# Two node tiles to a PSUM bank in the first of sixteen graph hops

## The edit

In hop 0, while the groups are made, fourteen tiles are summed instead of seven, two in each bank: tile t below 14 goes to bank t // 2, at column 0 or 192. Only the tile at column 0 sets the start flag. Each pair is reported when its second tile has its last product. The eleven other tiles follow whole; each waits until the pair in its bank has been read. The idle products ahead of a later group go from 55 to 8. The last loop over groups (hop 16) is as before, and the readers take their addresses from `result`.

```diff
+WAVE = 2 * HB
...
+        def place(hop, t):
+            if hop == 0 and t < WAVE:
+                return t // 2, t % 2 * 2 * F
+            return (hop * T + t) % HB, 0
+
+        def result(hop, t, half):
+            bank, at_col = place(hop, t)
+            return ps[0:P, bank, at_col + half * F:at_col + (half + 1) * F]
...
                 def product(hop, t, k):
-                    return pe.matmul(ps[:, (hop * T + t) % HB, 0:2 * F], at[:, k, t * P:t * P + 128], u[hop % 2][:, k, :],
-                                     start=(k == 0), stop=(k == T - 1), skip_group_check=True)
-
-                for hop in range(count + 1):
-                    by_group = HB if hop in (0, count) else 0
+                    bank, at_col = place(hop, t)
+                    return pe.matmul(ps[:, bank, at_col:at_col + 2 * F], at[:, k, t * P:t * P + 128], u[hop % 2][:, k, :],
+                                     start=(k == 0 and at_col == 0), stop=(k == T - 1), skip_group_check=True)
+
+                def wave():
+                    for g in range(NG):
+                        stay_warm(pe, idle, c["ident16"], 8 if g else 280)
+                        pe.wait_ge(s_u, g * G + G)
+                        for t in range(WAVE):
+                            if g == 0 and t < HB:
+                                pe.wait_ge(s_w, t + 1)
+                            for k in range(g * G, g * G + G):
+                                last = product(0, t, k)
+                            if g == NG - 1 and t % 2:
+                                last.then_inc(s_pe, 2)
+                    for t in range(WAVE, T):
+                        pe.wait_ge(s_w, min(t + 1, HB + 2 * (t - WAVE) + 2))
+                        for k in range(T):
+                            last = product(0, t, k)
+                        last.then_inc(s_pe, 1)
+
+                wave()
+                for hop in range(1, count + 1):
+                    by_group = HB if hop == count else 0
                     for g in range(NG if by_group else 0):
-                        if hop == 0:
-                            stay_warm(pe, idle, c["ident16"], 55 if g else 280)
                         pe.wait_ge(s_u, hop * T + g * G + G)
...
-                        act.activation(clo[:, b, :], ps[0:P, b, F:2 * F], ACT.Copy,
+                        act.activation(clo[:, b, :], result(hop, t, 1), ACT.Copy,
...
-                        v.scalar_tensor_tensor(uf[:, t, :], ps[0:P, b, 0:F], (cf if hop < count else cf_next)[:, t:t + 1],
+                        v.scalar_tensor_tensor(uf[:, t, :], result(hop, t, 0), (cf if hop < count else cf_next)[:, t:t + 1],
```

## What the kernel has to compute

```python
deg_inv_sqrt = where(deg > 0, rsqrt(max(deg, 1e-30)), 0)
norm = (deg_inv_sqrt[row] * deg_inv_sqrt[col])[:, None]
h = x
for _ in range(16):
    h_neighbors = segment_sum(norm * h[row], col, num_segments=N)
    h = 0.9 * h_neighbors + 0.1 * x
x = layernorm(x + h)
```

## Baseline

| | |
|---|---|
| median of 3 runs (lowest to highest) | 2062.03 us (2052.7 to 2751.44) |
| profiled execution: its time, its span | 2053.45 us, 2051.6 us |
| mean granted TensorE clock | 0.984 |
| TensorE products busy | 1953.0 us, 95% of the span |
| VectorE, ScalarE, GpSimd busy | 1275.5, 670.6, 731.1 us |

### Its profile

How to read it: one execution, slowest core, us unless ns; L and a number is a source line. 1 busy time by engine, 2 the same in 40 slices (tenths; PEclk the granted TensorE clock), 3 DMA queues, 4 the chain that set the end, 5 groups by cost and what they waited for, 6 DMA issues and landing times. The chain is left out here.

```text
span 2051.6 us, 57846 instructions
## 1 busy us (share of the span) xinstructions
PE 1953.0 (95%) x23792; PEld 1912.1 (93%) x23792; DVE 1275.5 (62%) x3489; ACT 670.6 (33%) x1919; POOL 731.1 (36%) x757
## 2 busy tenths in 40 slices
PE   4689899999998999999989999999999999999998
PEld 3579899999997999999989999999999999999988
DVE  8955688888884788888875444444444444445545
ACT  6843422222222222222223233323332333334334
POOL 2467377777776677777770000000000000000000
PEclk9899999999998999999999999999999999999999
DMA  3045456666665666666650000000000000000001
GB/s 84 1 121 150 132 147 172 171 172 172 168 170 139 155 174 170 170 173 171 169 151 2 2 2 2 2 1 2 2 2 2 2 2 2 1 2 2 2 2 25
DMA packets 153148, 163.61 MB, mean 80 GB/s; under 512 B 43697, under 2 KB 141612, under 8 KB 152885
## 3 DMA queue, kind: packets, MB, share of 16 engines
q1 hardware_dynamic: 100493, 83.89, 15.5%
q0 software_dynamic: 20464, 32.18, 8.5%
q10 hardware_dynamic: 31928, 43.84, 6.0%
HBM read 100.90 MB, written 58.89 MB: 78 GB/s over the span
## 5 line engine op out<-in xcount | busy, mean ns | idle before, releaser
L1381 POOL DMA_INDIRECT conv_rows<-messages,idx_all x572 | 555.5, 971 | 215.6 <-issue 148.5
L1431 PE MATMUL c_taken<-rows,conv_hot 125*128 125x192 f16 x6500 | 570.0, 246 | 0.9 <-DVE conv_hot L1498 0.8
L1431 PEld LDWEIGHTS c_taken<-rows,conv_hot 125*128 125x128 f16 x6500 | 534.1, 98 | 1.7 <-DVE conv_hot L1498 1.7
L1671 PE MATMUL l_ps<-rows,counts 125*128 125x192 f16 x5625 | 466.2, 246 | 4.4 <-DVE rows L1750 4.4
L1671 PEld LDWEIGHTS l_ps<-rows,counts 125*128 125x128 f16 x5625 | 464.0, 98 | 5.0 <-DVE rows L1750 5.0
L1498 DVE TENSOR_SCALAR conv_hot<-head_offset_srcs 125x640 f16<-125x640 f16 x1300 | 377.3, 347 | 92.3 <-PE c_taken L1431 83.8
L1671 PE MATMUL l_ps<-conv_rows,counts 125*128 125x192 f16 x5000 | 413.8, 246 | 0.0
L1671 PEld LDWEIGHTS l_ps<-conv_rows,counts 125*128 125x128 f16 x5000 | 412.6, 98 | 0.0
L1779 DVE SCALAR_TENSOR_TENSOR l_uf<-l_ps,l_cf,l_wide 125x96 f32<-125x96 f32 x400 | 127.1, 318 | 328.4 <-ACT l_wide L1717 328.3
L1508 DVE TENSOR_TENSOR_SCAN c_scanned<-c_mask,c_scanned,c_msg 96x512 f32<-96x512 bf16 x208 | 265.0, 1274 | 35.2 <-PE c_msg L1420 28.2
L1717 ACT ACTIVATE l_wide<-l_ps,l_cl 125x96 f32<-125x96 f32 x400 | 135.9, 340 | 302.6 <-PE l_ps L1671 296.0
(11 more groups left out here) (295 smaller groups left out, 1802.0 us busy)
## 6 DMA issues: line engine op xcount, KB each, us to landing
running_max<-c_back ACTq DMA_DIRECT2D x208, 192.0 KB
c_attr<-attr_halves SPq DMA_DIRECT2D x412, 64.0 KB
c_mask<-segment_mask SPq DMA_DIRECT2D x206, 96.0 KB
conv_rows<-messages,idx_all POOLq DMA_INDIRECT x572
head_srcs<-sources SPq DMA_DIRECT2D x50, 160.0 KB
l0a_raw<-in_ea_t SPq DMA_DIRECT2D x50, 132.8 KB
attr_halves<-l0a_hi SPq DMA_DIRECT2D x50, 66.4 KB, 2.0
attr_halves<-l0a_lo SPq DMA_DIRECT2D x50, 66.4 KB, 2.1
```

What stands on the lines that cost most here:

```text
L1381: pool.indirect_dma_start(out=gat[:, i % 2, j, :], out_offset=None, in_=c["y_d"], in_offset=bass.IndirectOffsetOnAxis(ap=idx_all[:, i * IT ...
L1431: return pe.matmul(acc[:, (NB * i + j // 2) % ACCS, j % 2 * (2 * F):(j % 2 + 1) * (2 * F)], hot[:, slot + k, j * ET:(j + 1) * ET], y[:, t, :],
L1671: return pe.matmul(ps[:, (hop * T + t) % HB, 0:2 * F], at[:, k, t * P:t * P + 128], u[hop % 2][:, k, :], start=(k == 0), stop=(k == T - 1) ...
```

## Measured

Change in run time: -0.58%.

| | before | changed |
|---|---|---|
| median (lowest to highest) | 2062.03 us (2052.7 to 2751.44) | 2045.78 us (2043.17 to 2053.86) |
| profiled execution: span | 2051.6 us | 2049.1 us |
| TensorE products | 23792, busy 1953.0 us | 23604, busy 1943.1 us |

The ratio of the times is 0.9942, 95% interval 0.9923 to 0.9961: 0.58% faster, about 12 us (8 to 16). It leaves out the one slow run of the kernel before (2751.44 us) and is not the quotient of the two medians, which would be 0.9921.

What follows compares the result with a forecast made beforehand. TensorE was taken to bound the kernel where the change acts. Hop 1 11.0 us earlier less a 1.2 us stall nets 9.8 us; from 2053.45 and 2062.03 that gives 2043.7 and 2052.2, predicted 2047 us, range 2038 to 2056.

Steps and rivals of the forecast that it cites:

- the predicted 9.8 us: Net gain over the kernel: hop 1 begins 11.0 us earlier, less a stall of about 1.2 us; half a per cent.
- Where the time is bound: From the last group to hop 1, TensorE runs without a gap: 485 products in 40.0 us, 82.5 ns each.
- That a doubled group still fits: Between groups in hop 0: 70 products and 8 idle ones take 6.2 us against starts about 7.3 us apart.
- What is given back: In hop 1 at tile 24: stored at 1131.4 but wanted at 1130.2, a stall of about 1.2 us.
- The later first tile: After the last group's start: first tile comes 0.41 us later, after ten products, not five; VectorE starts about 1101.3 us.
- The clock as the way to the other side: Wave and hop run partly at half clock, adding up to 20 us, about 2073 us; chance of slower 0.02.

## Review

### Why the prediction was right

Predicted were 2047 us (2038 to 2056); measured were 2045.78 us, a ratio of 0.9942 (0.9923 to 0.9961), about 12 us (8 to 16).

The main cause: the change moves 140 of the first hop's products from behind the last group of the state, where TensorE sets the end, into the time in which TensorE had waited for the state or run idle products. Hop 1 begins 55.48 us after the first group's first product where it was 66.48, 11.00 us sooner. 1.07 us of it is given back at once in hop 1, and the other 9.93 us stand unchanged at the end of hop 16 (883.79 us against 893.72). The measured 8 to 16 us contain them. The executions' mean granted clock varies, and time with it; a line of time against clock, fitted to all 47 executions of the kernel before, the changed one and two partial versions, gives the changed kernel 9.8 us (give or take 2.2, 95%) less at equal clock, an estimate close to the predicted 9.8 us. The kernel before is there by 19 later executions, with a median of 2056.09 us; the changed kernel was not run again beside them.

That the absolute time came within about 1 us of 2047 us is partly luck. The prediction set that number between 2043.7 and 2052.2 us, its 9.8 us taken from the profiled execution and from the median of the kernel before, and the two sets of executions of the kernel before have medians 6 us apart (2062.03 and 2056.09 us). What was foretold is the difference.

- **Where the time is bound: right.** The prediction had TensorE set the end from the last group on. There it ran without a gap, before and after, at 82.5 ns a product; 485 products became 345 there, 140 x 0.0825 = 11.55 us, less the 0.5 us by which the last group itself began later, counted from the first (27.01 us against 26.47).
- **That a doubled group still fits: right.** The prediction set 70 products and 8 idle ones, 6.2 us, against the 7.3 us from one group to the next. The trace has 0.88 us of idle time ahead of the second and the third group, and none from there on.
- **Where the 11.0 us come from.** TensorE stood waiting for a state only ahead of the first three groups. The 70 products moved into the first two of them are worth 70 x 0.0825 = 5.8 us. From the third group on TensorE has no gap, before or after, since the states of the fourth and fifth group follow the third's by 4.0 and another 0.8 us; there 70 more products take the place of 94 idle ones, and taking out the idle ones (94 x 0.056) is worth 5.3 us.
- **Both parts are needed for the whole of it.** With the 55 idle products cut to 8 and seven tiles as before, the kernel took 0.9995 of the time before (0.9977 to 1.0014): the last group came sooner, but all 485 products still followed. In its trace, the fastest of ten executions, the stretch shrank by 3.57 us; over the ten the mean granted clock was 0.981 against 0.984, and at equal clock the fitted line has this kernel 5.3 us (give or take 2.3) faster. With fourteen tiles and the 55 idle products kept, it took 0.9993 (0.9975 to 1.0012): a group then cost TensorE 8.85 us, more than the making of the state, and what was moved forward came back as a later last group (37.06 us after the first in place of 27.01). Each of these two traces had one group at a low granted clock; without it the stretches would be, by estimate, 61.9 and 63.9 us, gains of 4.6 and 2.6 where both together gain 11.0: alone, the cut lets TensorE wait 0.7 us for the fourth state, and the moved products begin the third group 3.2 us late.
- **What is given back: the right mechanism, a little smaller.** The prediction had 1.2 us, because fourteen tiles ready at once leave VectorE and ScalarE behind to the end of the hop, so that hop 1 waits for the last part of the state. It was 1.07 us: the pace was 1.196 us a tile, not 1.205. With ten tiles instead of fourteen hop 1 did not wait at all (827.24 us for hops 1 to 16, as before, against 828.31), and the gain to the end of hop 16 was 7.71 us. So the four further tiles were still worth 2.2 us.
- **The later first tile: right.** The prediction had the first tile read 0.41 us later, because a pair is reported together. It goes to ScalarE 1.09 us after the last group's start (1106.95 - 1105.86), where it was 0.67 (1099.89 - 1099.22). The 0.42 us, five products, are the price of reporting the pair here. The Trainium skill, page "PSUM — Partial Sum Buffer", section "PSUM bank collisions raise a hardware error", says that TensorE's write and another engine's read must not meet in one bank within the same partitions and has them guarded by bank (at its finest by bank and quadrant), not by address. No run here reads a bank while TensorE writes it. ScalarE's first read, before and changed:

```profile
1099.89 0.34 ACT L1717 ACTIVATE l_wide<-l_ps,l_cl 125x96 f32<-125x96 f32 x1 [6.51 <-issue]
```

```profile
1106.95 0.34 ACT L1744 ACTIVATE l_wide<-l_ps,l_cl 125x96 f32<-125x96 f32 x1 [7.44 <-issue]
```

- **The clock as the way to the other side: it did not come in the changed kernel's trace.** The prediction's strongest rival was a clock at half in this stretch, at up to 20 us. The granted clock was 1.00 from the first group to hop 1, and so it was in the trace of a kernel with no idle products there at all (54.58 us). Over the eight executions of the changed kernel the mean clock was 0.981 to 0.987, over 19 of the kernel before 0.980 to 0.988. A low clock did come for one group in three of the six traces, one of them with all 55 idle products, and made that group 1.7 us longer at most.

What stays open: whether the rest of the measured 12 us above 9.9 is more than chance, and how often a group runs at the low clock with each number of idle products; there is one trace of each kernel. Ten executions with 8 idle products and seven tiles had a lower mean clock than the kernel before, and the reason is not shown.

### What to carry to other kernels

Where an engine waits for its input in pieces and then has a long run that sets the end, work on the pieces that have come is worth its whole time where the engine would still have to wait for the next piece. Check this piece by piece: here the last two pieces came 4.0 and 0.8 us after the one before, not 7.3, so behind the third piece nothing was gained by moving work as such, and 5.3 us by taking out the idle products that stood there. Work that is finished in a bunch reaches the next engines in a bunch: set their pace against what is left of the producer's run to see whether they catch up before somebody needs the last item. When the stretch that changed is a small part of the program, compare traces from one landmark to the next, not span with span: here the spans differ by 2.5 us, the stretch by 11.0.

### What was not expected of the hardware

The closing stretch, the same instructions in all six kernels, took 25.41, 25.41, 26.64, 27.08, 32.69 and 32.70 us. TensorE had 2.07 to 2.08 us without work ahead of it each time; the granted clock then stayed at 1.00, or fell to 0.50 for a while, half of full speed. Two windows of the kernel with fourteen tiles and 55 idle products show the loss (before, the same two stretches took 8.90 and 16.51 us at 1.00). The last three figures of a row are granted clock, DMA share and GB/s:

```profile
1968.00:1980.20 12.20, 11.72 (x39) 5.94 (x40) 4.30 (x8) 5.36 (x15) 0.00 (x0) 0.72 0.00 0
1980.20:2000.70 20.50, 18.90 (x198) 18.30 (x196) 7.83 (x25) 9.83 (x24) 0.00 (x0) 0.75 0.02 4
```

Its timeline has a row inside the second stretch in which the clock fell while TensorE was at work, 50 products in 8.87 us that took 5.70 before. Two windows inside the row show the fall (TensorE alone):

```profile
1987.66 8.87 PE L1094 MATMUL g2w_py<-g2l_w,l_wide 96*125 96x96 f32 x50 [1.11 <-ACT l_wide L1129]
```

```profile
1988.60:1989.60 1.00, 1.00 (x12) 1.00 0.00 0
1990.60:1991.60 1.00, 1.00 (x7) 0.50 0.00 0
```

With the same instructions and the same gap, that is 7.3 us from one trace to another, two thirds of what the change moves. The Trainium skill, page "TensorE: Matmul & The Clock Gate", section "Part 1: The HAM clock gate", says that the number of slow products at a kernel's start varies from run to run of one kernel. The six traces, one of each kernel, show a like spread in the middle of the program, 25.41 to 32.70 us for one stretch.
